# Last round's softmax sums as rows per head, y in two blocks, ring roundings moved to the last layer

## The chip, the cores and the metric

The kernel runs on the 8 NeuronCores of one Trainium2 chip. Two cores share one of the 4 sequences (512 tokens, 256 features) and nothing is sent between them. The metric is the device time of the slowest core in microseconds.

## The reference, cut to what matters

```python
x = L0_attn_x                                                       # (4, 512, 256)
x = x + _L0_attn_ref(_layernorm(x), ...)                            # chunked gated linear attention
x = x + _L0_ffn_ref(_layernorm(x), ...)                             # 8 experts, all computed, weighted
x = x + _L1_attn_ref(_layernorm(x), ...)                            # causal attention, 16 heads of 16, rope
x = x + _L1_ffn_ref(_layernorm(x), ...)                             # 16 experts, top 4, and a shared one

# _L0_attn_ref, end: per head of 32 the output is normalised, gated, projected
o = (o - mu) / jnp.sqrt(var + EPS)
o = jax.nn.silu(g) * o
return o @ Wo
# _L1_attn_ref, end
probs = jax.nn.softmax(scores, axis=-1)
out = jnp.einsum('bhst,bthd->bshd', probs, v).reshape(B, S, KEY_DIM)
return out @ wo + bo + residual
# _L1_ffn_ref, core
h = jax.nn.silu(jnp.einsum('td,edh->teh', xf, w1)) * jnp.einsum('td,edh->teh', xf, w3)
y = jnp.einsum('teh,ehd,te->td', h, w2, cw)
```

## The kernel before, in words

It is written by hand, engine by engine: each engine's program is a list in a fixed order, and semaphores join them. Products run in pairs: a number is rounded to fp32r (`_hi`), the rest is kept (`_lo`), and `mm3` (L77 to L79) makes three products of them. All of it has four stages.

**Linear attention** (`linear_attention`, all 512 tokens on each core, in two halves f of 256 tokens). At its end VectorE makes y = gate times root (`scaled`, L430), ScalarE rounds it (`high`, L323), VectorE takes the rest (`rest`, L434), TensorE projects (`projected`), and VectorE adds to x (`added`, L461). Features lie in KC = 2 blocks of 128 partitions; each of these operations takes both blocks, 512 columns, at once. VectorE's order at the end is scaled(1), added(0), rest(1), and then the statistics (L705) of the next stage's layer norm.

**Experts of layer 0** (`experts`): 16 chunks of weights from a ring of 8 slots. For each chunk the DMA brings `ring_raw`, ScalarE rounds it (`stream.high`, L164), GpSimd takes the rest (`stream.low`, L170, whole or in pieces), and TensorE makes gate, up and down products.

**Attention of layer 1** (`rotary_attention`): each core has NS = 2 tiles of 128 queries. 16 heads go through in NST = 4 rounds t of 4 heads (HPT). Round t has six scores for the maxima (L1489), whose maxima VectorE takes (L1324), the maxima's turning (L1500), six key products (L1513, L1516), exponentials on ScalarE (L1181), weighted values (L1527). Rounds are interleaved by hand. The value projection of tile 3, `values(3, (0,))`, stands behind the second score of round 0. The sums of the weights come as row DH1 = 16 of each head's 32 output rows. In rounds 0 to 2 `sums` (L1537) makes of them a number per token and head, token on the partition, `inverse` inverts these 8 columns (L1346), and `inverses_spread` (L1545) spreads them by products with one inverse row each. In the last round, LAST, which goes by halves of 128 tokens (PARTS), `sums_last` (L1552) makes the sums already spread over 128 partitions, and `inverse_last` inverts all 128 columns (L1356). Then product with o_raw (`scaled_last`, L1362), o_hi on ScalarE, o_lo (GpSimd for the first half, L1129, VectorE for the second, L1367, behind the first half's addition to xo, L1402), and the output projection `projected(k, i)`, round k, half i, three products each.

**Experts of layer 1** (`experts` again, 25 chunks, numbered from CH0): the router's weights are worked out on VectorE (L986 to L1016, then L765 to L769, which gives `x_wx` and is what GpSimd waits for as "routed"), meanwhile TensorE makes gate and up of chunks 0 to 9 (`ahead` = 9). Of the first RING = 8 chunks, ScalarE and GpSimd round 0 to 5 ahead and during attention, 6 and 7 in its rounds 2 and 3, and from 8 on in this stage: 8 and 9 in six pieces ahead of "routed", the others whole behind it. L170 stands for GpSimd's part of all of them.

## Time and profile before

| | |
|---|---|
| median of 3 runs | 244.9 us (244.68 to 244.99) |
| profiled execution's own time | 243.66 us |
| span of its slowest core, core 6 | 241.6 us |
| spans of the eight cores | 239.2 to 241.6 us |
| TensorE products busy | 223.9 us, 93% |
| VectorE, ScalarE, GpSimd busy | 157.9, 127.1, 122.4 us |
| ring_lo on GpSimd (L170) | 101 instructions, 84.7 us |

The profile is of one execution, on its slowest core. Each engine's time is that of its instructions; the idle time before an instruction is put down to what released it. An engine with much busy time need not be the one that is waited for.

### The profile page before, as it was taken

To read this page: it belongs to the slowest core of one execution; us is meant where nothing else is said; L and a number is where in the kernel's file an instruction comes from. 1 tells how busy PE (TensorE), PEld (TensorE's weight loads), DVE (VectorE), ACT (ScalarE), POOL (GpSimd) and SP (SyncE) were. 2 spreads that over 40 slices of the span, in tenths; PEclk is the share of its full clock that TensorE was granted. 3 is DMA by queue.
4 is the path that set the end of the run, shared out by engine and by line. 5 is a ranking of instruction groups with operands and counts; after the bars stand their busy time and mean duration, and the time that the engine had idled before them with its cause. 6 is when DMAs were issued, how large, how long until landed. Compare 5 with 4: busy or idle time off the path is not lost.

```text
span 241.6 us, 4558 instructions; the slowest of 8 cores (239.2 to 241.6 us)
## 1 busy us (share of the span) xinstructions
PE 223.9 (93%) x1619; PEld 183.4 (76%) x1624; DVE 157.9 (65%) x431; ACT 127.1 (53%) x254; POOL 122.4 (51%) x146
## 2 busy tenths in 40 slices
PE   7698998799999999999899889998989999999994
PEld 2677866388788888889688645564758999999984
DVE  3779677858675655535876687883385966445582
ACT  2479874233344436436245257858526539666241
POOL 7408780200999536349100368565513569998100
PEclk9799999999999999999999799999999999999999
DMA  6998000692022324240860000000019704660001
GB/s 141 303 332 269 7 3 0 172 290 72 3 65 87 112 67 129 68 113 19 190 203 0 0 0 4 0 4 1 3 31 293 265 0 132 189 172 36 0 3 43
DMA packets 10166, 23.07 MB, mean 95 GB/s; under 512 B 2080, under 2 KB 3616, under 8 KB 10016
## 3 DMA queue, kind: packets, MB, share of 16 engines
q1 hardware_dynamic: 10144, 22.79, 32.0%
q8 instruction: 13, 0.21, 0.3%
q14 instruction: 9, 0.07, 0.1%
HBM read 22.52 MB, written 0.26 MB: 94 GB/s over the span
## 4 chain that ended last, share of the span: by engine, by line
PE 76%; DVE 13%; ACT 4%; DMA 2%; issue 2%; SPq 1%; POOL 0%; DVEq 0%; ACTq 0%
PE psum L77 20%; PE psum L78 18%; PE psum L79 18%; PE psum L1489 3%; PE psum L1527 2%; DMA con<-in_con 2%; PE psum L1513 2%; DVE psum L1324 2%; PE psum L533 2%; PE psum L1516 1%; PE psum L86 1%; ACT a_q_stack L1169 1%; DVE x_st L705 1%; PE psum L843 1%; PE psum L549 1%
## 5 line engine op out<-in xcount | busy, mean ns | idle before, releaser
L170 POOL TENSOR_TENSOR ring_lo<-ring_raw,ring_hi 128x128 fp32r<-128x128 f32 (+2 forms) x101 | 84.7, 870 | 57.6 <-ACT ring_hi L164 27.9
L77 PE MATMUL psum<-x_xT_hi,ring_hi 128*128 128x256 f32 (+1 forms) x166 | 54.4, 328 | 0.0
L78 PE MATMUL psum<-x_xT_lo,ring_hi 128*128 128x256 f32 (+1 forms) x166 | 53.5, 323 | 0.0
L79 PE MATMUL psum<-x_xT_hi,ring_lo 128*128 128x256 f32 (+1 forms) x166 | 53.5, 322 | 0.0
L751 DVE TENSOR_TENSOR x_gat<-psum,x_sil 128x256 f32<-128x256 f32 (+1 forms) x41 | 21.5, 526 | 30.3 <-PE psum L79 29.8
L164 ACT ACTIVATE ring_hi<-ring_raw 128x768 fp32r<-128x768 f32 x41 | 33.6, 842 | 4.5 <-DMA ring_raw<-in_f 4.5
L671 ACT ACTIVATE x_sil<-psum 128x256 f32<-128x256 f32 (+1 forms) x41 | 18.9, 466 | 32.5 <-PE psum L79 32.5
L79 PEld LDWEIGHTS psum<-x_xT_hi,ring_lo 128*128 128x128 f32 x166 | 31.2, 188 | 2.8
L77 PEld LDWEIGHTS psum<-x_xT_hi,ring_hi 128*128 128x128 f32 x166 | 31.2, 188 | 2.7 <-issue 0.2
L78 PEld LDWEIGHTS psum<-x_xT_lo,ring_hi 128*128 128x128 f32 x166 | 31.3, 188 | 2.2
L77 PE MATMUL psum<-ring_hi,x_h_hi 128*128 128x256 f32 x114 | 32.6, 286 | 0.3 <-DVE x_h_lo L775 0.2
L78 PE MATMUL psum<-ring_lo,x_h_hi 128*128 128x256 f32 x114 | 31.9, 280 | 0.0
L79 PE MATMUL psum<-ring_hi,x_h_lo 128*128 128x256 f32 x114 | 31.8, 279 | 0.0
L692 ACT ACTIVATE x_h_hi<-psum 128x256 fp32r<-128x256 f32 (+1 forms) x38 | 18.0, 473 | 13.5 <-DVE psum L785 13.5
L785 DVE TENSOR_TENSOR psum<-psum,x_gat 128x256 f32<-128x256 f32 (+1 forms) x38 | 20.5, 541 | 5.5 <-remote 2.0
L77 PEld LDWEIGHTS psum<-ring_hi,x_h_hi 128*128 128x128 f32 x114 | 21.4, 188 | 1.8 <-DVE x_h_lo L775 0.9
L78 PEld LDWEIGHTS psum<-ring_lo,x_h_hi 128*128 128x128 f32 x114 | 21.4, 188 | 0.5
L775 DVE TENSOR_TENSOR x_h_lo<-psum,x_h_hi 128x256 fp32r<-128x256 f32 (+1 forms) x38 | 20.1, 528 | 2.4 <-ACT x_h_hi L692 2.0
L79 PEld LDWEIGHTS psum<-ring_hi,x_h_lo 128*128 128x128 f32 x114 | 21.4, 188 | 0.0
L1324 DVE CUSTOM_DVE_ANT_0 psum<-psum,conb 128x512 f32<-128x512 f32 (+1 forms) x32 | 17.3, 578 | 4.7 <-PE psum L1489 4.7
L1181 ACT ACTIVATE a_prob<-psum 128x512 f32<-128x512 f32 x24 | 14.2, 597 | 7.6 <-PE psum L1516 7.5
L1489 PE MATMUL psum<-a_k_stack,a_q_stack 128*128 128x512 f32 (+1 forms) x32 | 10.5, 405 | 2.0 <-ACT a_q_stack L1169 1.7
(314 smaller groups left out, 408.5 us busy)
## 6 DMA issues: line engine op xcount, KB each, us to landing
ring_raw<-in_f SPq DMA_DIRECT2D x41, 384.0 KB, 5.2
l_w_raw<-in_w SPq DMA_DIRECT2D x1, 1024.0 KB, 6.6
l_rope<-in_rope SPq DMA_DIRECT2D x1, 836.5 KB, 10.7
con<-in_con SPq DMA_DIRECT2D x1, 528.5 KB, 7.1
x<-in_x SPq DMA_DIRECT2D x2, 256.0 KB, 3.3
a_w_raw<-in_w SPq DMA_DIRECT2D x1, 512.0 KB, 7.0
l_sel_raw<-in_stack SPq DMA_DIRECT2D x1, 512.0 KB, 7.7
l_wo_raw<-in_wo SPq DMA_DIRECT2D x1, 512.0 KB, 9.2
```

Of the source, the lines that this page charges most:

```text
L77: pe.matmul(out, w_hi, x_hi, start=first, stop=False, skip_group_check=True)
L78: pe.matmul(out, w_hi, x_lo, start=False, stop=False, skip_group_check=True)
L79: return pe.matmul(out, w_lo, x_hi, start=False, stop=last, skip_group_check=True)
L164: act.activation(self.of(c).hi[:, :], self.of(c).raw[:, :], ACT.Copy).then_inc(self.s["high"], 1)
L170: last = pool.tensor_tensor(self.of(c).lo[:, part], self.of(c).raw[:, part], self.of(c).hi[:, part].bitcast(f32), ALU.subtract)
L671: act.activation(sil[c % DEEP][:, :], gate_at(c), ACT.Silu).then_inc(s["silu"], 1)
L692: act.activation(h_hi[c % HB][:, :], h_of(c), ACT.Copy).then_inc(s["h_hi"], 1)
L751: dve.tensor_tensor(gat[c % NG][:, :], up_at(c), sil[c % DEEP][:, :], ALU.mult).then_inc(s["gated"], 1)
L775: dve.tensor_tensor(h_lo[c % HB][:, :], h_of(c), h_hi[c % HB][:, :].bitcast(f32), ALU.subtract).then_inc(s["h_lo"], 1)
L785: dve.tensor_tensor(h_of(c), weights, gat[c % NG][:, :], ALU.mult).then_inc(s["scaled"], 1)
L1324: last = dve.tensor_tensor_reduce(score, score, later, 1.0, -BIG, ALU.add, ALU.max, mx[:, slot, h:h + 1])
L1489: last = pe.matmul(out[:, e, :], q_stack[t % 3][:, h, slot * P:(slot + 1) * P], k_stack[t % 3][:, 0:seen], start=(e == 0), stop=True, skip ...
```

## The change

The last round's sums (`sums_last`) become 4 columns, one per head, with the token on the partition, in the first columns of the same banks. `inverse_last` inverts those 4, and a new `spread_last` spreads them by four one-row products into the columns that `scaled_last` reads. TensorE's order at the end: spread_last and the second sums stand ahead of projected(0, 0), the second spread ahead of projected(0, 1). In the first layer y, y_hi and y_lo go by blocks of 128 features, the projection runs over blocks outside and tiles inside, and rest(1) stands ahead of added(0). `values(3, (0,))` stands ahead of round 0's scores. The roundings of ring chunks 6 and 7 leave attention's rounds: ScalarE does them in the last stage, one rounding behind each gate from chunk 1 on; GpSimd does chunks 6 to 9 in pieces ahead of "routed".

```diff
@@ -319,8 +319,9 @@
             act.activation(rs[:, :, of(f)], lv[:, :, of(f)], ACT.Exp, scale=-0.5).then_inc(s["o_rstd"], 1)
 
         def high(f):
-            act.wait_ge(s["y"], f + 1)
-            act.activation(y_hi[:, :, of(f)], y[:, :, of(f)], ACT.Copy).then_inc(s["y_hi"], 1)
+            for k in range(KC):
+                act.wait_ge(s["y"], KC * f + k + 1)
+                act.activation(y_hi[:, k, of(f)], y[:, k, of(f)], ACT.Copy).then_inc(s["y_hi"], 1)
 
         root(0)
         act.wait_ge(s["o_psum"], NT)
@@ -427,11 +428,13 @@
         def scaled(f):
             dve.wait_ge(s["gated"], f + 1)
             dve.wait_ge(s["o_rstd"], f + 1)
-            dve.tensor_tensor(y[:, :, of(f)], sg[:, :, of(f)], rs[:, :, of(f)], ALU.mult).then_inc(s["y"], 1)
+            for k in range(KC):
+                dve.tensor_tensor(y[:, k, of(f)], sg[:, k, of(f)], rs[:, k, of(f)], ALU.mult).then_inc(s["y"], 1)
 
         def rest(f):
-            dve.wait_ge(s["y_hi"], f + 1)
-            dve.tensor_tensor(y_lo[:, :, of(f)], y[:, :, of(f)], y_hi[:, :, of(f)].bitcast(f32), ALU.subtract).then_inc(s["y_lo"], 1)
+            for k in range(KC):
+                dve.wait_ge(s["y_hi"], KC * f + k + 1)
+                dve.tensor_tensor(y_lo[:, k, of(f)], y[:, k, of(f)], y_hi[:, k, of(f)].bitcast(f32), ALU.subtract).then_inc(s["y_lo"], 1)
 
         masked(0)
         masked(1)
@@ -451,8 +454,8 @@
         gated(1)
         rest(0)
         scaled(1)
+        rest(1)
         added(dve, 0)
-        rest(1)
 
     def added(dve, f):
 
@@ -557,13 +560,13 @@
             last.then_inc(s["var_psum"], 1)
 
         def projected(f):
-            pe.wait_ge(s["y_lo"], f + 1)
             pe.wait_ge(s["wo_lo"], 1)
-            for i in range(CH * f, CH * (f + 1)):
-                for k in range(KC):
+            for k in range(KC):
+                pe.wait_ge(s["y_lo"], KC * f + k + 1)
+                for i in range(CH * f, CH * (f + 1)):
                     tt = slice(i * P, (i + 1) * P)
                     last = mm3(pe, bank(f)[:, (i % CH) * D:(i % CH + 1) * D], y_hi[:, k, tt], y_lo[:, k, tt],
-                               wo.hi[:, k, :], wo.lo[:, k, :], k == 0, k == KC - 1)
+                               wo.hi[:, k, :], wo.lo[:, k, :], k == 0 and i % CH == 0, k == KC - 1)
             last.then_inc(s["wo_psum"], 1)
 
         pe.wait_ge(s["con_in"], 16)
@@ -674,12 +677,10 @@
         for c in early[:1]:
             stream.high(act, first_chunk + c)
         act.preload_act_table_set(SILU_SET)
-        for c in range(DEEP):
+        for c in range(ahead):
             gate(c)
-        for c in early[1:]:
-            stream.high(act, first_chunk + c)
-        for c in range(DEEP, ahead):
-            gate(c)
+            if 1 <= c < len(early):
+                stream.high(act, first_chunk + early[c])
         act.wait_ge(s["wT_psum"], 1)
         act.activation(wT[:, :], bank(7)[0:WR, :].bitcast(bf16)[:, 0:n], ACT.Copy).then_inc(s["wT"], 1)
         for c in range(chunks):
@@ -1061,7 +1062,7 @@
     q_stack = [sb(f"q_stack{i}", [P, HPT, TQ], f32r) for i in range(3)]
     prob = [sb(f"prob{i}", [P, T]) for i in range(NU)]
     mx = sb("mx", [P, NS, HPT])
-    rinv = sb("rinv", [P, TQ])
+    last_inv = sb("last_inv", [P, NS, HPT])
     o_raw, o_t = ([sb(f"{k}{i}", [P, TQ]) for i in range(2)] for k in ("o_raw", "o_t"))
     row_inv = sb("row_inv", [P, NS, HPT])
     o_hi, o_lo = sb("o_hi", [P, NST, TQ], f32r), sb("o_lo", [P, NST, TQ], f32r)
@@ -1072,9 +1073,11 @@
     stacks, misc = bank(1), bank(7)
 
     outs = lambda t, at: bank(0)[:, (t % 2) * TQ + at.start:(t % 2) * TQ + at.stop] if (t, at.start) != (LAST, P) else bank(1)[:, 0:P]
-    sums_at = lambda part: (bank(4) if part == LAST + NS - 1 else misc)[:, PARTS[part][1]]
     row_sums = misc[:, 0:NS * HPT]
     spread_inv = misc[:, TQ:2 * TQ]
+    last_bank = lambda part: bank(4) if part == LAST + NS - 1 else misc
+    last_rows = lambda part: last_bank(part)[:, 0:HPT]
+    last_spread = lambda part: last_bank(part)[:, TQ:TQ + P]
     q_bank = lambda t: misc if t == 0 else stacks
     v_bank = lambda m: bank((0, 6)[m])
     on_act = lambda t: HPT if t == 1 else HPT // 2
@@ -1119,9 +1122,6 @@
             for c in range(CH0 + NEXT + 2 * t - 2, CH0 + NEXT + 2 * t):
                 stream.low(pool, c, 6)
         low(0)
-        pool.wait_ge(s["parts"], NST * TOPS)
-        stream.low(pool, CH0 + NEXT + 4, 6)
-        stream.low(pool, CH0 + NEXT + 5, 6)
         low(1)
         low(2)
         t, at = PARTS[LAST]
@@ -1202,8 +1202,6 @@
             exps(t, 0)
             if t >= 1:
                 finished_raw(t - 1)
-            if t == LAST:
-                stream.high(act, CH0 + RING - 1)
             exps(t, 1)
             exps(t, 2)
             if t + 2 < NST:
@@ -1211,8 +1209,6 @@
             exps(t, 3)
             if t + 2 < NST:
                 q_stacked(t + 2)
-            elif t < LAST:
-                stream.high(act, CH0 + RING - 2)
             exps(t, 4)
             if t >= 2:
                 finished_hi(t - 2)
@@ -1353,13 +1349,13 @@
 
         def inverse_last(part):
             dve.wait_ge(s["sum_psum"], part + 1)
-            dve.reciprocal(rinv[:, PARTS[part][1]], sums_at(part)).then_inc(s["recip"], 1)
+            dve.reciprocal(last_inv[:, part - LAST, :], last_rows(part)).then_inc(s["recip"], 1)
 
         def scaled_last(part):
             t, at = PARTS[part]
-            dve.wait_ge(s["recip"], part + 1)
+            dve.wait_ge(s["inv_psum"], part + 1)
             dve.wait_ge(s["o_lo"], t - 1)
-            dve.tensor_tensor(o_t[t % 2][:, at], o_raw[t % 2][:, at], rinv[:, at], ALU.mult).then_inc(s["o_t"], 1)
+            dve.tensor_tensor(o_t[t % 2][:, at], o_raw[t % 2][:, at], last_spread(part), ALU.mult).then_inc(s["o_t"], 1)
 
         def low_last(part):
             t, at = PARTS[part]
@@ -1549,7 +1545,14 @@
         def sums_last(part):
             pe.wait_ge(s["o_raw"], part + 1)
             pe.wait_ge(s["o_t"], LAST)
-            pe.matmul(sums_at(part), rope[:, R_SUM:R_SUM + P], o_raw[LAST % 2][:, PARTS[part][1]], start=True, stop=True, skip_group_check=True).then_inc(s["sum_psum"], 1)
+            pe.matmul(last_rows(part), o_raw[LAST % 2][:, PARTS[part][1]], rope[:, R_ROW:R_ROW + HPT], start=True, stop=True, skip_group_check=True).then_inc(s["sum_psum"], 1)
+
+        def spread_last(part):
+            pe.wait_ge(s["recip"], part + 1)
+            for h in range(HPT):
+                last = pe.matmul(last_spread(part)[32 * h:32 * h + 32, :], last_inv[:, part - LAST, h:h + 1].broadcast_to([P, 32]), ident,
+                                 start=True, stop=True, tile_position=(0, 32 * h), skip_group_check=True)
+            last.then_inc(s["inv_psum"], 1)
 
         pe.wait_ge(ready["sel"], 1)
         pe.wait_ge(s["rot_lo"], 2)
@@ -1557,11 +1560,10 @@
         values(2)
         pe.wait_ge(s["rot_lo"], 3)
         queries_stacked(0)
+        values(3, (0,))
         for m in range(NU):
             scores(0, m)
-            if m == 1:
-                values(3, (0,))
-            elif m == 2:
+            if m == 2:
                 keys_stacked(1)
             elif m == 3:
                 values(3, (1,))
@@ -1618,9 +1620,11 @@
         weighted(LAST, NT - 1)
         pe.wait_ge(ready["wo"], 1)
         pe.wait_ge(s["max"], NU * NST)
+        spread_last(LAST)
+        sums_last(LAST + 1)
         projected(0, 0)
+        spread_last(LAST + 1)
         projected(0, 1)
-        sums_last(LAST + 1)
         for i in range(NS):
             for k in range(1, LAST):
                 projected(k, i)
@@ -1710,7 +1714,7 @@
                     attention1 = rotary_attention(nc, place, second, x, xo, psum, con, conb, a1, rotary_weights, stream)
             with ExitStack() as place:
                 stream.more(nc, place)
-                experts1 = experts(nc, place, second, "x1", xo, NS, psum, con, conb, stream, CH0, CH1, small[1], E1, top_route, range(RING, 12),
+                experts1 = experts(nc, place, second, "x1", xo, NS, psum, con, conb, stream, CH0, CH1, small[1], E1, top_route, range(RING - 2, 12),
                                    {c - 12: c for c in range(12, CH1)}, 9)
 
         def load_router(sp, layer):
@@ -1771,7 +1775,7 @@
                 pool.wait_ge(stream.s["used"], CH0)
                 attention1["gpsimd"](pool)
                 experts1["gpsimd"](pool)
-                for c in range(CH0 + RING, CH0 + RING + 2):
+                for c in range(CH0 + RING - 2, CH0 + RING + 2):
                     stream.low(pool, c, 6)
                 pool.wait_ge(experts1["routed"], 1)
                 for c in range(CH0 + RING + 2, CH0 + CH1):
```

Three places in the order of instructions. First VectorE at the end of the first layer (a_y, a_y_hi, a_y_lo are y and its two parts, a_sg the gate, x_st the next stage's statistics). Before:

```order
L425 TENSOR_TENSOR a_sg<-psum,a_sg 128x2x256
L430 TENSOR_TENSOR a_y<-a_sg,a_rs 128x2x256
L425 TENSOR_TENSOR a_sg<-psum,a_sg 128x2x256
L434 TENSOR_TENSOR a_y_lo<-a_y,a_y_hi 128x2x256
L430 TENSOR_TENSOR a_y<-a_sg,a_rs 128x2x256
L461 TENSOR_TENSOR x<-x,psum 128x512
L434 TENSOR_TENSOR a_y_lo<-a_y,a_y_hi 128x2x256
L705 BN_STATS x_st<-x 128x6 x2
```

and now:

```order
L426 TENSOR_TENSOR a_sg<-psum,a_sg 128x2x256
L432 TENSOR_TENSOR a_y<-a_sg,a_rs 128x256 x2
L426 TENSOR_TENSOR a_sg<-psum,a_sg 128x2x256
L437 TENSOR_TENSOR a_y_lo<-a_y,a_y_hi 128x256 x2
L432 TENSOR_TENSOR a_y<-a_sg,a_rs 128x256 x2
L437 TENSOR_TENSOR a_y_lo<-a_y,a_y_hi 128x256 x2
L464 TENSOR_TENSOR x<-x,psum 128x512
L706 BN_STATS x_st<-x 128x6 x2
```

The rest of the second half moved ahead of the addition to x, and each step on y is two instructions.

Second, TensorE at the end of attention's last round (a_prob are the exponentials, a_o_raw the outputs before division, l_rope holds constants, l_wo the output weights, a_last_inv the inverses). Before:

```order
L1527 MATMUL psum<-a_prob,l_vs 32x128 x20
L1552 MATMUL psum<-a_o_raw,l_rope 128x128
L1527 MATMUL psum<-a_prob,l_vs 32x128 x4
L77 MATMUL psum<-l_wo_hi,a_o_hi 128x256
L78 MATMUL psum<-l_wo_lo,a_o_hi 128x256
L79 MATMUL psum<-l_wo_hi,a_o_lo 128x256
L77 MATMUL psum<-l_wo_hi,a_o_hi 128x256
L78 MATMUL psum<-l_wo_lo,a_o_hi 128x256
L79 MATMUL psum<-l_wo_hi,a_o_lo 128x256
L1552 MATMUL psum<-a_o_raw,l_rope 128x128
```

and now:

```order
L1523 MATMUL psum<-a_prob,l_vs 32x128 x20
L1548 MATMUL psum<-l_rope,a_o_raw 128x4
L1523 MATMUL psum<-a_prob,l_vs 32x128 x4
L1553 MATMUL psum<-con,a_last_inv 32x128 x4
L1548 MATMUL psum<-l_rope,a_o_raw 128x4
L77 MATMUL psum<-l_wo_hi,a_o_hi 128x256
L78 MATMUL psum<-l_wo_lo,a_o_hi 128x256
L79 MATMUL psum<-l_wo_hi,a_o_lo 128x256
L1553 MATMUL psum<-con,a_last_inv 32x128 x4
L77 MATMUL psum<-l_wo_hi,a_o_hi 128x256
```

The second sums stand ahead of the first projected product, and two spreads of four products each are new.

Third, ScalarE at the start of the last stage (x_ez is the router's exponential, x_sil the activated gate, ring_hi a rounded chunk). Before:

```order
L978 ACTIVATE x_ez<-psum 128x32
L164 ACTIVATE ring_hi<-ring_raw 128x768
L676 ACT_TABLE_LOAD
L671 ACTIVATE x_sil<-psum 128x256 x4
L164 ACTIVATE ring_hi<-ring_raw 128x768 x3
L671 ACTIVATE x_sil<-psum 128x256 x5
L684 ACTIVATE x_wT<-psum 128x256
```

and now:

```order
L979 ACTIVATE x_ez<-psum 128x32
L164 ACTIVATE ring_hi<-ring_raw 128x768
L679 ACT_TABLE_LOAD
L674 ACTIVATE x_sil<-psum 128x256 x2
L164 ACTIVATE ring_hi<-ring_raw 128x768
L674 ACTIVATE x_sil<-psum 128x256
L164 ACTIVATE ring_hi<-ring_raw 128x768
L674 ACTIVATE x_sil<-psum 128x256
```

Two more roundings stand here, chunks 6 and 7; the row of GpSimd's pieces ahead of "routed" grew from 12 to 24, and 12 left attention.

## Rows read from the trace of the kernel before

**Rows 1.** The page: the chain that ended last, shares of the span by engine
```profile
PE 76%; DVE 13%; ACT 4%; DMA 2%; issue 2%; SPq 1%; POOL 0%; DVEq 0%; ACTq 0%
```

**Rows 2.** The list of cores: the profiled core
```profile
core 6: 241.6 us, clock 0.984
```

**Rows 3.** Timeline, end of the first layer: start us, us, engine, line, out<-in
```profile
38.43 0.69 DVE L430 TENSOR_TENSOR a_y<-a_sg,a_rs 128x512 f32<-128x512 f32 x1 [0.98 <-ACT a_rs L319]
...
39.15 0.63 ACT L323 ACTIVATE a_y_hi<-a_y 128x512 fp32r<-128x512 f32 x1 [0.83 <-DVE a_y L430]
...
39.82 0.69 DVE L434 TENSOR_TENSOR a_y_lo<-a_y,a_y_hi 128x512 fp32r<-128x512 f32 x1
...
40.43 0.75 DVE L705 BATCH_NORM_STATS2 x_st<-x 128x6 f32<-128x256 f32 x2
...
42.75 0.69 DVE L461 TENSOR_TENSOR x<-x,psum 128x512 f32<-128x512 f32 x1
```

**Rows 4.** Timeline: a copy of 256 columns on ScalarE
```profile
131.11 0.42 ACT L1160 ACTIVATE a_qrot_hi<-a_qrot 128x256 fp32r<-128x256 f32 x1 [1.69 <-DVE a_qrot L1303]
```

**Rows 5.** Timeline of core 4, round 0: scores, first maximum, maxima turned
```profile
132.74 0.73 PE L1489 MATMUL psum<-a_k_stack,a_q_stack 128*128 128x512 f32 x2 [0.93 <-ACT a_q_stack L1169]
...
133.89 0.14 DVE L1324 DVE_READ_ACCUMULATOR2_ANT a_mx<- 128x1 f32 x1
...
134.29 0.39 PE L1489 MATMUL psum<-a_k_stack,a_q_stack 128*128 128x512 f32 x1
...
139.40 0.38 PE L1500 MATMUL psum<-con,l_mparts 128*128 128x128 f32 x2
```

**Rows 6.** Timeline of core 6: first scores, maxima turned
```profile
133.71 0.73 PE L1489 MATMUL psum<-a_k_stack,a_q_stack 128*128 128x512 f32 x2 [0.93 <-ACT a_q_stack L1169]
...
141.50 0.38 PE L1500 MATMUL psum<-con,l_mparts 128*128 128x128 f32 x2
```

**Rows 7.** Timeline, last round and output projection, by engine
```profile
173.53 0.43 PE L1527 MATMUL psum<-a_prob,l_vs 128*32 128x128 f32 x8
...
173.88 0.38 PE L77 MATMUL psum<-l_wo_hi,a_o_hi 128*128 128x256 f32 x1
...
174.68 0.38 PE L1552 MATMUL psum<-a_o_raw,l_rope 128*128 128x128 f32 x2
...
175.85 0.19 PEld L77 LDWEIGHTS psum<-l_wo_hi,a_o_hi 128*128 128x128 f32 x1 [0.29 <-POOL a_o_lo L1129]
...
174.02 0.28 ACT L1188 ACTIVATE a_o_raw<-psum 128x128 f32<-128x128 f32 x1 [0.24 <-PE psum L1527]
...
169.81 0.21 DVE L1346 RECIPROCAL a_row_inv<-psum 128x8 f32<-128x8 f32 x1 [0.80 <-PE psum L1537]
...
173.63 0.96 DVE L1356 RECIPROCAL a_rinv<-psum 128x128 f32<-128x128 f32 x1 [2.23 <-PE psum L1552]
...
177.85 0.42 DVE L1402 TENSOR_TENSOR xo<-xo,psum 128x256 f32<-128x256 f32 x1
```

**Rows 8.** Timeline, start of the last expert layer: GpSimd, VectorE, TensorE
```profile
185.27 2.56 POOL L170 TENSOR_TENSOR ring_lo<-ring_raw,ring_hi 128x128 fp32r<-128x128 f32 x6 [8.99 <-ACT ring_hi L164]
...
190.44 3.46 POOL L170 TENSOR_TENSOR ring_lo<-ring_raw,ring_hi 128x128 fp32r<-128x128 f32 x6 [2.61 <-ACT ring_hi L164]
...
196.10 21.97 POOL L170 TENSOR_TENSOR ring_lo<-ring_raw,ring_hi 128x768 fp32r<-128x768 f32 x12 [2.20 <-DVE x_wx L769]
...
186.24 0.38 DVE L994 TENSOR_TENSOR x_gsame<-x_gsame,e_side 128x32 f32<-128x32 f32 x1
...
195.84 0.18 DVE L769 CAST x_wx<-x_rest 128x32 bf16<-128x32 f32 x1
...
196.29 0.28 PE L77 MATMUL psum<-x_xT_hi,ring_hi 128*128 128x256 f32 x1
...
198.00 0.38 PE L77 MATMUL psum<-x_xT_hi,ring_hi 128*128 128x256 f32 x1
...
199.67 0.39 PE L77 MATMUL psum<-ring_hi,x_h_hi 128*128 128x256 f32 x1
```


## The prediction

> **What bounds the kernel now.** The page's chain of work that ended last comes first: three quarters of it is TensorE [rows 1], so a step counts only where TensorE stands still, or gets more to do. The list of cores comes next: the profiled core is the slowest, and its mean granted clock, 0.984, is below full speed [rows 2]. Then I read the timeline of each place that the diff touches and looked there for the wait that ends last. There are four places.
>
> **1. y by blocks (end of the first layer).** The reader is to see that VectorE sets the pace [rows 3]. y of the second half runs 38.43 to 39.12, y_hi on ScalarE 39.15 to 39.78, the first half's x is added meanwhile, y_lo starts at 39.82, the statistics at 40.43. The second half of x is added at 42.75 only, behind those statistics and the roots. TensorE's last product for it is long done by then, so starting that product earlier is worth nothing, and only the statistics' start counts. Now two operations of 256 columns replace one of 512. One takes 0.42 on ScalarE [rows 4] and as much on VectorE (xo's addition, [rows 7]) against 0.63 and 0.69, and the next may start 0.08 before the end of the one in front (39.82 + 0.69 against 40.43) [rows 3], so block 1 follows block 0 by 0.34. y: 38.43 and 38.77, done at 39.19. y_hi: 38.89 to 39.31, then 39.23 to 39.65. y_lo: 39.35 and 39.69. x now stands behind both: 40.03 to 40.72. The statistics need that x and start 0.04 behind its end, at 40.76 instead of 40.43. **+0.33.** Before, y_lo stood between x and its statistics and hid the end of x. If they could follow by the 0.61 from one start to the next, it is +0.21; with 0.42 for each start-to-start step, +0.45. The first half's product starts some 0.3 earlier, and nothing waits for it.
>
> **2. The values' product ahead of the scores.** On an undisturbed core the first two scores of round 0 start at 132.74 after 0.93 idle, the third at 134.29, and the turning of the maxima at 139.40 [rows 5]. The moved five products stand between the second and the third; they take 0.82 at most (133.47 to 134.29), and fit the hole. But the third score then waits for the first maximum, read out at 133.89 + 0.14 = 134.03, and starts at 134.09, 0.20 earlier than now. Behind a wait its weights are not loaded ahead, which costs 0.11 to the next product (in the six that run from 173.88 to 174.68 [rows 7] the first takes 0.22, the others 0.12). So the keys are stacked 0.09 earlier: **−0.09**. The bounds are 0 and, on the profiled core, −1.2: there the same stretch took 141.50 − 133.71 = 7.79 [rows 6] against 139.40 − 132.74 = 6.66 [rows 5], 1.13 more at the lower clock. I take −0.09, since a core without a drop sets the limit.
>
> **3. The last round's sums.** Before, the first part goes: sums, a reciprocal of 128 columns at 173.63, 0.96 long, VectorE's product right behind at 174.62, o_hi, o_lo, and TensorE goes on at 175.85, after 0.29 without a load [rows 7]. Now the reciprocal has 4 columns; that of 8 took 0.21 [rows 7]. The reciprocal is done at about 173.65. TensorE cannot use it yet: the last weighted products run from 173.53 to 173.88 [rows 7]. Four one-row products (8 records, as those: 0.36) last to 174.24, VectorE's product starts at 174.38 instead of 174.62, and o_lo is there at 175.61. That is 0.24 earlier. But now TensorE's own work ends last. From 173.88, in start-to-start times: spread 0.36; a wait to 174.33 for the second o_raw (174.02 + 0.28); sums 0.22; projected(0,0) 0.35 (six products take 0.80 with the switch at either end, so 0.12 each); a wait to 175.00 for the second inverse, 0.10; spread 0.36; projected(0,1) 0.35; then three times 0.35 for slot 0: 176.76. Before, the same point was 176.20 (175.85 + 0.35). xo's first addition waits for it, o_lo of the second part stands behind that on VectorE, and the last projected products behind that, as before. So xo's second addition moves from 177.85 [rows 7] to 178.41: **+0.56**. Each reciprocal gives back 0.75, but two spreads of 0.36 and two new waits, all on TensorE, cost more than the idle time that TensorE had. Bounds: 8 records without the switch's idle, 0.28, make it +0.40; 0.1 more at each of two changes of operand +0.76.
>
> **4. Ring roundings later.** In rounds 2 and 3 two ring_hi of 0.85 leave ScalarE and twelve pieces of ring_lo leave GpSimd. In the list of waits none of TensorE's in those rounds names them; its pauses there name VectorE's maxima and inverses, so this is worth 0 (ScalarE is at most 0.85 sooner, and waits for TensorE's keys again one step later). GpSimd pays later. Before, it had two chunks to do ahead of the routing: 185.27 to 187.83, then 190.44 to 193.90, and from 196.10 on 1.84 a chunk [rows 8]. Now it has four. Six pieces take 2.56 undisturbed, but 3.46 beside the router's large comparisons on VectorE, 0.45 for each that it meets; and VectorE pays too: L994 took 0.38 between pieces, L769, of the same size, 0.18 with GpSimd idle [rows 8]. Worked through: chunk 6 185.27 to 187.83, chunk 7 from 188.06; 18 pieces of 0.43 are 7.74, and four comparisons at 0.48 make 1.9: done at 197.7. The router's end, 196.02 before, falls behind four comparisons delayed by 0.2 each and six small operations delayed by 0.2 each, to 198.0. Chunk 9 is wanted at 196.29 [rows 8] and comes 1.4 late; chunk 10, which starts behind the routing, comes at 198.05 + 1.84 = 199.89, wanted at 198.00. TensorE resumes 1.94 late; the 0.2 that it waited for x_h_lo at 199.67 [rows 8] vanishes in that: **+1.7**. From there GpSimd's 1.84 is below TensorE's 2.1 a chunk, so the loss is neither regained nor grown. Lower end: no more meetings than the 0.9 of the second chunk before, +0.35. Upper end: +1.94.
>
> What GpSimd and VectorE do to each other is row first: 3.46 against 2.56 [rows 8]. The Trainium skill, SBUF — State Buffer, section Who interferes with whom, says that a VectorE instruction with two SBUF inputs takes turns with a GpSimd instruction that reads SBUF, each blocking the other for its whole length, and that a reduction never does. By that rule the comparisons of the router all meet the moved pieces, and the fourth term is the 1.7 above; were there no such turns, GpSimd would be done at 195.8 and the term would be 0.
>
> **Sum.** 0.33 − 0.09 + 0.56 + 1.7 = +2.5 us. Against the profiled execution's own 243.66 that is 246.2; the median of the runs shown, 244.9, lies 1.24 above it, so the forecast is **247.4 us**. A measurement of this kernel can tell about 0.2%, 0.49 us, from no change.
>
> **The rivals.**
> GpSimd keeps up: the pieces slip between VectorE's operations and the fourth term is 0.35. For it speaks that chunk 8's pieces kept 2.56 [rows 8]; against it the 3.46 of the next. 0.33 − 0.09 + 0.40 + 0.35 = +1.0: 245.9.
> One more clock drop: y's second product may start 0.74 earlier (39.35 + 0.42 against 39.82 + 0.69) and the statistics come 0.33 later, so TensorE's hole ahead of the next layer grows by some 1.1. A drop costs 1.13 (7.79 against 6.66): 248.5.
> The two cancel: GpSimd keeps up, and the drop behind the scores' hole does not come back: +1.0 − 1.13: 244.8, no change.
> Faster: the clock. The time is that of the slowest core, and the slowest core is one that dropped behind the 0.93 hole [rows 2, 6]. The moved product fills that hole. If the slowest core of a usual execution drops there and stays low for three times as long, 3.4 us come back: 247.4 − 3.4 = 244.0. It decides from 3.0 us on. For it: the usual execution is 1.24 slower than the profiled one. Against it: a new wait of 0.6 opens right behind, and the mean clock of 0.984 leaves little for such a length [rows 2].
> That the change doesn't do what it says gets no chance: the order of the instructions shows all four parts.
>
> **How the numbers follow.** The forecast's case has 0.56, GpSimd keeping up 0.16, one more drop 0.08: all three slower by over 0.49, together 0.80. The cancelling case 0.10 is within, and the clock 0.10 faster. The range reaches from the fourth term's lower end with half a drop given back, 245.9 − 0.6 = 245.3, to one more drop, 248.5; it leaves out the last two cases.
>
> **What would show it.** y_lo's last block ends near 40.1 and the first statistics start 0.3 later against y's start. The scores' wait is gone and a new one of 0.6 stands ahead of the third. In the last round TensorE never waits for GpSimd's o_lo, and from its first one-row product to xo's second addition nearly all is products. In the last layer TensorE waits over a microsecond on ring_lo ahead of chunks 9 and 10, the ring_lo pieces run without a pause from chunk 7 on, and the router's small operations take 0.38 where they took 0.19. I am wrong if no ring_lo wait appears there: then the fourth term, two thirds of the sum, is gone.

## The result, and the profile after

The changed kernel takes 246.91 us (median of 9 runs, 245.52 to 247.06), the kernel before 244.76 (9 runs, 243.57 to 244.99): a ratio of 1.0077 (95% interval 1.0056 to 1.0098), slower, by less than 1%. The profiled execution takes 245.84 us with a span of 243.6; of before it was 243.66 with 241.6 [rows 2]. The forecast was 247.4, in a range of 245.3 to 248.5.

Clock first: the list of cores of the changed kernel.

```profile
core 4: 242.9 us, clock 1.000
...
core 6: 243.6 us, clock 0.993
```

Core 4 went from 239.2 us at a clock of 1.000 to 242.9, so 3.7 longer (0.84 of it ahead of y, which starts at 37.52 and 38.36 on that core; TensorE's waits for loads at the start differ from execution to execution, on core 6 for example 2.0 and 2.7 us for the constants); the slowest core only 2.0. The rest is read stage by stage on core 6, each time against an event in the same stage.

**y by blocks**, timeline of VectorE [rows 3]:

```profile
39.03 0.76 DVE L432 TENSOR_TENSOR a_y<-a_sg,a_rs 128x256 f32<-128x256 f32 x2 [1.03 <-ACT a_rs L319]
39.94 0.76 DVE L437 TENSOR_TENSOR a_y_lo<-a_y,a_y_hi 128x256 fp32r<-128x256 f32 x2
40.62 0.68 DVE L464 TENSOR_TENSOR x<-x,psum 128x512 f32<-128x512 f32 x1
41.33 0.75 DVE L706 BATCH_NORM_STATS2 x_st<-x 128x6 f32<-128x256 f32 x2
```

From y's start to the statistics 2.30, before 40.43 − 38.43 = 2.00: **+0.30**. x's addition now ends 0.03 ahead of them, nothing hides it.

**Values ahead of the scores**, timeline of TensorE [rows 5, 6]:

```profile
134.63 0.73 PE L1485 MATMUL psum<-a_k_stack,a_q_stack 128*128 128x512 f32 x2
135.98 0.50 PE L1485 MATMUL psum<-a_k_stack,a_q_stack 128*128 128x512 f32 x1 [0.62 <-DVE a_mx L1320]
...
141.20 0.38 PE L1496 MATMUL psum<-con,l_mparts 128*128 128x128 f32 x2
```

The 0.93 of idle time ahead of the scores is gone, a wait of 0.62 stands behind two of them. Scores to the turning of the maxima: 6.57, before 6.66 on an undisturbed core, **−0.09**, and 7.79 on core 6, which ran part of it at half clock.

**Last round** [rows 7]:

```profile
173.25 0.43 PE L1523 MATMUL psum<-a_prob,l_vs 128*32 128x128 f32 x8
173.25 0.18 DVE L1352 RECIPROCAL a_last_inv<-psum 128x4 f32<-128x4 f32 x1 [2.12 <-PE psum L1548]
173.58 0.42 PE L1553 MATMUL psum<-con,a_last_inv 128*32 128x128 f32 x8
...
174.07 0.39 PE L1548 MATMUL psum<-l_rope,a_o_raw 128*128 128x4 f32 x2
...
174.84 0.43 PE L1553 MATMUL psum<-con,a_last_inv 128*32 128x128 f32 x8
...
175.20 0.39 PE L77 MATMUL psum<-l_wo_hi,a_o_hi 128*128 128x256 f32 x1
...
178.27 0.42 DVE L1398 TENSOR_TENSOR xo<-xo,psum 128x256 f32<-128x256 f32 x1
```

From the last weighted products to xo's second addition 5.02, before 177.85 − 173.53 = 4.32: **+0.70**. (Each spread is four products with weights of 128x32, one column of inverses repeated 32 times; the "one-row products" of the prediction are these.) The reciprocal shrank from 0.96 to 0.18, and TensorE never waits for GpSimd's o_lo; its own two spreads fill the time.

**Last expert layer** [rows 8]. Two lines of the kernel before, the router's exponential on ScalarE and the first large comparison on VectorE:

```profile
184.26 0.20 ACT L978 ACTIVATE x_ez<-psum 128x32 f32<-128x32 f32 x1 [0.93 <-PE psum L851]
...
188.69 0.68 DVE L1003 TENSOR_TENSOR x_less<-x_ms 128x512 f32<-128x512 f32 x1
```

Now, ScalarE, GpSimd, VectorE, TensorE:

```profile
184.69 0.20 ACT L979 ACTIVATE x_ez<-psum 128x32 f32<-128x32 f32 x1 [0.93 <-PE psum L852]
...
185.70 12.08 POOL L170 TENSOR_TENSOR ring_lo<-ring_raw,ring_hi 128x128 fp32r<-128x128 f32 x24 [9.98 <-ACT ring_hi L164]
198.34 5.47 POOL L170 TENSOR_TENSOR ring_lo<-ring_raw,ring_hi 128x768 fp32r<-128x768 f32 x3 [0.56 <-DVE x_wx L770]
...
189.29 0.96 DVE L1004 TENSOR_TENSOR x_less<-x_ms 128x512 f32<-128x512 f32 x1
...
194.07 0.68 DVE L1011 TENSOR_REDUCE x_rank<-x_less 128x32 f32<-128x512 f32 x1
...
197.45 0.37 DVE L768 CAST x_wx<-x_rest 128x32 bf16<-128x32 f32 x1
197.85 0.19 DVE L769 TENSOR_TENSOR x_rest<-x_rest,x_wx 128x32 f32<-128x32 f32 x1
...
191.73 0.36 PE L77 MATMUL psum<-x_xT_hi,ring_hi 128*128 128x256 f32 x1 [0.60 <-DVE x_gat L752]
...
197.84 0.38 PE L77 MATMUL psum<-x_xT_hi,ring_hi 128*128 128x256 f32 x1 [0.23 <-POOL ring_lo L170]
...
200.22 0.39 PE L77 MATMUL psum<-x_xT_hi,ring_hi 128*128 128x256 f32 x1 [0.41 <-POOL ring_lo L170]
...
201.73 0.28 PE L77 MATMUL psum<-ring_hi,x_h_hi 128*128 128x256 f32 x1
```

The router's x_ez is at 184.26 before and 184.69 now. The stage so starts 0.43 later. The first down product behind chunk 10's gate and up went from 199.67 to 201.73, less 0.43: **+1.63**. The 24 pieces need 12.08 instead of the 10.24 of four undisturbed 2.56; the four large comparisons take 0.90 to 0.96, where before three took 0.68 and the last 0.92; small operations take 0.36 to 0.39 beside a piece and 0.19 without one, and the reduction keeps its 0.68. VectorE runs without a pause from 185.02 to the x_gat that TensorE waits for at 191.73, so the two roundings more on ScalarE are not what holds it back.

In sum 0.30 − 0.09 + 0.70 + 1.63 = 2.54 us at full clock. The medians differ by 2.15: something is given back. Core 4, at full clock in both, is 2.9 longer behind y's start and has none of it.

**How the experiments are read.** "At full clock" below is the mean span of all cores, over all executions of one kernel, whose mean clock is 0.999 or more, with their number. It leaves out what a lower clock costs, and it is compared within one group of runs that shared a chip: e1 to e4, e5 to e9, and e10 to e13. A core "drops" where its granted clock falls to half for a few us. Shares of cores below 0.989, those that dropped most, are of the cores at 0.975 or more. In the first group most executions had dies at a granted clock of 0.81 for a long stretch, so no medians are read from it, and such executions stand in the medians of the other groups but not in their ratios.

### The profile page after: what moved, and what is told of

It is laid out like the page before. It is cut to its first block, busy times and chain, and to the rows that moved or that the text cites. A ratio compares the mean times of both kernels' runs of the same rounds, so it can differ in the third digit from the quotient of the medians.

```text
span 243.5 us, 4600 instructions; the slowest of 8 cores (242.7 to 243.6 us)
## 1 busy us (share of the span) xinstructions
PE 224.0 (92%) x1640; PEld 182.4 (75%) x1640; DVE 158.4 (65%) x435; ACT 127.7 (52%) x256; POOL 123.1 (51%) x146
## 4 chain that ended last, share of the span: by engine, by line
PE 69%; DVE 18%; ACT 5%; issue 3%; DMA 3%; POOL 1%; SPq 1%; DVEq 0%; ACTq 0%
PE psum L77 17%; PE psum L78 16%; PE psum L79 16%; PE psum L1523 3%; DMA con<-in_con 3%; PE psum L1485 3%; DVE psum L1320 2%; PE psum L1509 2%; PE psum L536 2%; PE psum L1512 1%; PE psum L86 1%; DVE x_st L706 1%; PE psum L559 1%; PE psum L476 1%; DVE x_gat L752 1%
## 5 line engine op out<-in xcount | busy, mean ns | idle before, releaser
L86 PE MATMUL psum<-conb 128*128 128x512 bf16 (+1 forms) x38 | 10.1, 377 | 2.2 <-DVE x_st L706 1.5
```

## The experiments

| run | at full clock, us (cores) | before, same group | median, us; ratio, 95% interval |
|---|---|---|---|
| e1_ring | 241.28 (9) | 239.59 (8) | |
| e2_sums | 240.43 (4) | 239.59 | |
| e3_y | 239.97 (3) | 239.59 | |
| e4_values | 239.48 (6) | 239.59 | |
| e5_low_first | 240.34 (23) | 239.85 (64) | 245.37; 1.0019, 1.0000 to 1.0038 |
| e7_one_moved | 240.65 (14) | 239.85 | 245.86; 1.0035, 1.0016 to 1.0054 |
| e8_whole | none | 239.85 | 251.33; 1.0286, 1.0266 to 1.0305 |
| e9_best | 240.43 (29) | 239.85 | 244.21; 0.9972, 0.9950 to 0.9994 |
| e10_change | 242.78 (15) | 240.05 (34) | 246.62; 1.0068, 1.0046 to 1.0091 |
| e11_values | 239.97 (19) | 240.05 | 243.59; 0.9941, 0.9921 to 0.9960 |
| e12_values_y | 240.02 (19) | 240.05 | 243.94; 0.9967, 0.9949 to 0.9986 |
| e13_no_ring | 241.27 (35) | 240.05 | 245.30; 1.0011, 0.9996 to 1.0025 |

### One part at a time

Each of these four is the kernel before with the lines of one part of the diff.

**e1_ring.** 

> The kernel before with the ring roundings moved and nothing else. Theory (GpSimd has four chunks instead of two ahead of the routing, and the moved pieces and the router's comparisons lengthen each other): +1.6 us in the median, the two waits for ring_lo ahead of chunks 9 and 10 in the last layer are there, and the comparisons of the router take 0.9 instead of 0.7. Rival A (in the changed kernel the router met the pieces only because the three other parts shifted it): +0.35 or less and no wait over 0.5. Rival B (moving the roundings out of rounds 2 and 3 gives something back there): under +1.3, with the stretch from the turning of the maxima to the last round's sums shorter by 0.3 or more.

**e2_sums.** 

> The kernel before with the last round's sums as rows per head and nothing else. Theory (TensorE's own work ends last, two spreads and the waits around them): +0.7 us, xo's second addition 5.0 behind the start of the last weighted products instead of 4.3. Rival (the last round is partly covered by what follows, since the next layer's statistics of slot 0 also wait for other work): +0.2 or less although the last round itself is 0.7 longer.

**e3_y.** 

> The kernel before with y by blocks and nothing else. Theory (x's addition stands behind both y_lo blocks and its end shows ahead of the statistics): +0.3 us, statistics 2.30 behind y's start instead of 2.00. Rival (the first half's product is earlier and takes the clock with it, so a core drops its clock ahead of the next layer): +1.1 or more, with a lower granted clock on the slowest core.

**e4_values.** 

> The kernel before with the values' product ahead of the scores and nothing else. Theory (undisturbed cores set the limit): -0.1 us, not to be told from no change. Rival (the slowest core is mostly one that dropped its clock behind the idle time ahead of the scores, and the drop goes): -0.7 to -1.2, and no core with a stretch from the scores to the turning of the maxima of over 7.2.

At full clock: +1.69, +0.84, +0.38, −0.11, together 2.80. The whole change (e10_change) is +2.73. Only 4 and 3 cores stand behind the middle two, and a single core's span scatters by some 0.4; the stage readings 0.70 and 0.30 are the firmer ones. The theories of e1_ring and e2_sums hold, their rivals fall: in e1_ring, on core 0 at clock 0.999, the four comparisons take 0.90 to 0.97, and TensorE waits 0.6 in two waits for ring_lo and 0.6 in one for x_gat; in e2_sums xo's second addition stands 5.02 to 5.03 behind the weighted products on cores 2 and 3. In e3_y no core dropped its clock ahead of the next layer; the low clocks of that run lie elsewhere (below). e4_values had one core in 18 with a clock below 0.989, where before had 13 in 30: the hint that led to e11_values. One core of its profiled execution, core 5, dropped at the scores all the same.

### Is the router or GpSimd's queue the bound?

**e7_one_moved:** one chunk's roundings moved instead of two. Against e1_ring, cut:

```diff
+        pool.wait_ge(s["parts"], NST * TOPS)
+        stream.low(pool, CH0 + NEXT + 4, 6)
...
+            elif t < LAST:
+                stream.high(act, CH0 + RING - 2)
...
-                for c in range(CH0 + RING - 2, CH0 + RING + 2):
+                for c in range(CH0 + RING - 1, CH0 + RING + 2):
```

> The kernel before with the roundings of one chunk moved instead of two (three chunks on GpSimd ahead of the routing). On cores with clock 1.0, before is 239.6 and both moved 241.3. Theory (GpSimd's queue alone sets the arrival of chunks 8 to 10, each moved chunk costs 3.0 of it, and the routing at 196.0 is the other bound): GpSimd is done at about 194.9 and ready at the routing, so what is left is the router's own delay, three comparisons of 0.2: +0.4 to +0.7, 240.0 to 240.3, and no wait for ring_lo over 0.7. Rival (each chunk moved costs the same): +0.85, 240.45.

+0.80, half of e1_ring's 1.69: the rival's number, not mine. The timeline of core 4 (clock 1.000), GpSimd and the last two operations of the routing, tells why:

```profile
183.14 9.58 POOL L170 TENSOR_TENSOR ring_lo<-ring_raw,ring_hi 128x128 fp32r<-128x128 f32 x18 [8.98 <-ACT ring_hi L164]
...
194.67 0.18 DVE L767 CAST x_wx<-x_rest 128x32 bf16<-128x32 f32 x1
...
194.93 7.28 POOL L170 TENSOR_TENSOR ring_lo<-ring_raw,ring_hi 128x768 fp32r<-128x768 f32 x4 [2.21 <-DVE x_wx L767]
```

GpSimd is done at 192.72 and then stands still for 2.21, as in the kernel before (2.20 [rows 8]). So its queue isn't the limit. What moved is the routing: from x_ez at 182.13 to its end at 194.85 are 12.72, on the same core before 182.13 to 193.90, 11.77, and in e1_ring 13.57. Each moved chunk costs the router on VectorE 0.9, and chunk 10, whose rounding starts only behind the routing, cannot be there earlier than 1.84 behind it.

**e8_whole:** as e1_ring, the four chunks in one piece each.

```diff
                 for c in range(CH0 + RING - 2, CH0 + RING + 2):
-                    stream.low(pool, c, 6)
+                    stream.low(pool, c)
```

> Both chunks' roundings moved as in e1_ring, but the four chunks ahead of the routing rounded in one piece each on GpSimd instead of six. Theory (GpSimd and VectorE take turns at SBUF, an instruction at a time): a comparison of the router that meets a piece waits for all of it, so one or more of them take over 2.0 instead of 0.7 to 0.95; GpSimd, with four waits instead of twenty-four, is done before 195.5 instead of 197.8, and the time lies under e1_ring's by 0.5 or more: 240.8 or less on cores with clock 1.0. Rival A (they share bandwidth and stretch each other in proportion): no comparison over 1.2, GpSimd done at 195 or before. Rival B (the pieces cost what they cost, contention plays no part): the comparisons keep 0.68 and the time is 239.9 or less.

Timeline of core 0, GpSimd, VectorE, TensorE:

```profile
186.26 5.38 POOL L170 TENSOR_TENSOR ring_lo<-ring_raw,ring_hi 128x768 fp32r<-128x768 f32 x3 [0.86 <-ACT ring_hi L164]
...
186.26 0.17 DVE L995 TENSOR_SCALAR x_gm<-x_grank 128x8 f32<-128x8 f32 x1
186.46 1.69 DVE L996 TENSOR_SCALAR x_pen<-x_gm 128x8 f32<-128x8 f32 x1
188.19 1.75 DVE L997 TENSOR_TENSOR x_ms<-x_sc,x_gm 128x32 f32<-128x32 f32 x1
189.97 1.73 DVE L998 TENSOR_TENSOR x_ms<-x_ms,x_pen 128x32 f32<-128x32 f32 x1
...
192.07 0.68 DVE L1001 TENSOR_TENSOR x_less<-x_ms 128x512 f32<-128x512 f32 x1
...
192.30 0.55 PE L77 MATMUL psum<-x_xT_hi,ring_hi 128*128 128x256 f32 x1 [4.80 <-DVE x_gat L749]
```

Taking turns is shown in the plainest way: operations of 0.19 take 1.7 beside pieces of 1.79 (5.38 / 3), the pieces stay as long as undisturbed ones, and the comparison behind them is back to 0.68. Had both stretched in proportion, the pieces would be longer too, so that rival falls. But of what was written down ahead of the run two signs missed: no comparison met a piece, so none took over 2.0, since the pieces were over by then, and the time went up by 2.9%, where I expected it below e1_ring's. The three short operations stood ahead of x_gat on VectorE, TensorE waited 4.80 for that on this core, and ran part of the next microseconds at half clock (granted 0.76 from 190 to 194, 0.82 from 194 to 198). The routing ended 16.60 behind x_ez instead of 11.77. GpSimd was done at 191.64, and TensorE waited for none of its pieces. What the Trainium skill says (SBUF — State Buffer, Who interferes with whom: who comes first holds the shared ports for a whole instruction, the other is blocked) the trace agrees with; the length of GpSimd's instruction is the price that VectorE pays for each one it meets.

### The order on VectorE in the last round

**e5_low_first:** e2_sums, with

```diff
-        added(dve, 0)
         low_last(LAST + 1)
+        added(dve, 0)
```

> The kernel before with the last round's sums alone (as in e2_sums), and VectorE's last o_lo (low_last) put ahead of xo's first addition. Read on cores with a granted clock of 1.0, where before is 239.6 and e2_sums 240.4. Theory (of the 0.7 to 0.8 that the sums cost, the last wait of TensorE, for an o_lo that stands behind the addition on VectorE, is 0.6 late for no reason of its own): the last projected products follow slot 0's without a wait, and the time is that of before or 0.1 above it: 239.6 to 239.8. Rival (TensorE's own work sets the end already): 240.2 or more.

+0.49 at full clock: the rival; the theory falls. TensorE's last wait was 0.16 long in the changed kernel and not 0.6, as I had counted it. Without it, timeline of core 4:

```profile
172.76 0.43 PE L1529 MATMUL psum<-a_prob,l_vs 128*32 128x128 f32 x8
...
176.97 0.28 PE L77 MATMUL psum<-l_wo_hi,a_o_hi 128*128 128x256 f32 x1
...
177.66 0.41 DVE L1404 TENSOR_TENSOR xo<-xo,psum 128x256 f32<-128x256 f32 x1
```

4.90 from the weighted products to the second addition, before 4.32, in the change 5.02. So 0.58 is TensorE's own work, and no order on VectorE takes it away.

**e9_best:** the three parts other than the ring roundings, with both orders on VectorE mended.

```diff
-        rest(1)
         added(dve, 0)
+        rest(1)
...
-        added(dve, 0)
         low_last(LAST + 1)
+        added(dve, 0)
```

> The three other parts together without the ring roundings, with both orders on VectorE mended: low_last ahead of xo's first addition, and x's addition ahead of y_lo of the second half, as before the change. Theory (each part's loss is one operation standing in the wrong place on VectorE): on cores with clock 1.0 239.5 or less (before 239.6), and the median of undisturbed executions 0.0 to 0.8 below before, since the drop of the clock behind the scores' idle time comes less often. Rival (the parts cost by themselves): 240.2 or more.

+0.58 at full clock, so the theory falls there and the sums cost by themselves, and yet its median is 0.28% below before. Of its cores 6 in 94 had a clock below 0.989, of before in the same group 65 in 218.

### Who sets the time: the clock of the slowest core

**e10_change:** the changed kernel again. 

> The changed kernel once more, beside the three that follow, for the median and for many cores' spans and clocks on one chip. Theory (the parts add up on a core at full clock, 0.3 to 0.4 + 0.7 + 1.7 - 0.1; the slowest core gains by fewer drops of the clock behind the scores' idle time): cores with clock 1.0 at 242.6 against 239.85 of before, +2.7 to +3.0, while the medians differ by 2.0 to 2.3 only. Rival (no effect of the clock, the parts are smaller together than one by one): cores with clock 1.0 at 242.0, and the share of cores with a clock under 0.989 the same as before, 0.3.

242.78 against 240.05 at full clock, +2.73, as the theory says. The medians differ by 1.60 only, less than the 2.0 to 2.3 expected, and 10 of 48 cores are below 0.989, where before has 72 of 196.

**e11_values:** the kernel before with only the following, the same kernel as e4_values:

```diff
+        values(3, (0,))
         for m in range(NU):
             scores(0, m)
-            if m == 1:
-                values(3, (0,))
-            elif m == 2:
+            if m == 2:
```

> The kernel before with the values' product ahead of the scores alone, as in e4_values, now beside executions without a lasting throttle. Theory (that product fills the idle time behind which cores drop their clock; of 18 cores in e4_values one had dropped, of 216 of before 78): cores with clock 1.0 at 239.7, share of cores under 0.989 at most 0.12, slowest core 241.0 to 242.0, median 0.5 to 1.3 below before. Rival (the drops came from the chip's state and not from the idle time): share 0.3, median 0.1 below before.

In this group before has cores at three levels: clock near 1.0 with 240.05 us (34 cores), near 0.992 with 241.07 (71), near 0.985 with 242.49 (69). Its slowest core is nearly always one below 0.989 (in 22 of 23 executions), though only 72 of all 196 cores are. In e11_values 2 of 58 are. At full clock e11_values gains 0.08; its median is 1.43 us below before, a little more than expected. By the ratio that is 0.59%, and the fastest version of this study.

Where the drops are, the granted clock by windows shows. Core 2 of e10_change (span 244.4), core 3 of e7_one_moved (243.7) and core 6 of the kernel before (241.6), two stretches each (the column behind POOL's count is the clock):

```profile
8.00:15.00 7.00, 6.18 (x28) 6.11 (x29) 4.21 (x14) 3.33 (x6) 3.21 (x4) 0.51 0.91 269
134.00:141.00 7.00, 5.44 (x28) 3.67 (x26) 5.30 (x18) 3.58 (x8) 2.36 (x1) 1.00 0.00 0
```
```profile
8.00:15.00 7.00, 5.40 (x35) 4.65 (x36) 5.77 (x17) 3.87 (x8) 3.20 (x4) 1.00 0.98 302
134.00:141.00 7.00, 7.00 (x23) 5.08 (x21) 3.87 (x13) 2.44 (x6) 0.75 (x1) 0.52 0.00 0
```
```profile
8.00:15.00 7.00, 6.49 (x35) 6.06 (x36) 4.87 (x13) 3.59 (x8) 3.26 (x4) 0.76 1.02 322
134.00:141.00 7.00, 6.19 (x24) 4.65 (x25) 4.91 (x18) 2.74 (x6) 0.85 (x2) 0.76 0.00 0
```

There are two places: the start, where TensorE has waited for loads (2.8 us for the constants on core 2, 2.0 on core 6), and the first scores, behind the idle 0.93. A clock of 0.5 there is the 1.2 GHz level. With the values' product in its old place, 21 of the 56 cores in seven profiled executions (before, e1_ring, e2_sums, e3_y, e5_low_first, e7_one_moved, e8_whole) dropped in the second; with it ahead of the scores 4 of 56 (the change twice, e4_values, e9_best, e11_values to e13_no_ring). The drop at the start comes with either order, and twice as long on some cores, as on core 2 above: so the changed kernel still has slow cores. Why it has more of them than e11_values (10 in 48, 2 in 58) stays open. So does what in the new order keeps the clock up: the 0.93 of idle time goes, but a wait of 0.62 opens behind two scores, and no run takes the two apart.

### The remaining two

**e12_values_y:** values ahead, y by blocks, x's addition left ahead of the second half's y_lo. 

> The values' product ahead of the scores, and y by blocks with x's addition left ahead of the second half's y_lo. Theory (in e9_best this order took the second addition of x 4.27 behind y's start, against 4.32 before and 4.63 in the change): cores with clock 1.0 within 0.1 of e11_values, and its median as that one's. Rival (the earlier product of y changes the clock ahead of the next layer, or the two smaller steps cost elsewhere): 0.3 or more above e11_values.

At full clock it equals e11_values (240.02, 239.97), so y by blocks costs nothing in that order. The median is 0.35 above, which is the rival's size, with intervals that overlap and 10 of 94 cores below 0.989 against 2 of 58: whether that is more than the drops' chance stays open.

**e13_no_ring:** the change without the ring roundings' part. 

> The changed kernel with the ring roundings back in rounds 2 and 3 of attention; the other three parts stay. Theory (the parts add up): cores with clock 1.0 at 240.7 to 240.9, that is 1.7 to 1.9 below e10_change, no wait for ring_lo over 0.3 in the last layer, median 244.5 to 245.0. Rival (with the last round 0.7 longer the roundings in attention would have been hidden or paid for anyway): less than 1.3 below e10_change.

241.27, 0.4 above what I expected, and 1.51 below e10_change: between theory and rival. The median, 245.30, is 0.3 above the expected range too. The three other parts together cost 1.22 here, where the single runs add up to 1.11 and the stage readings to 0.91. On its cores 2 and 4, both at clock 1.000, TensorE waits for no ring_lo at all in that stage. The ring part costs 1.5 to 1.7.

## Why the prediction was right, and where not

- **y by blocks:** +0.33 said, +0.30 measured in the stage, by the mechanism named: x's end is no longer hidden. e12_values_y, which hides it again, costs nothing.
- **Last round:** the mechanism held, TensorE's own work ends last. The term was mis-sized, 0.56 for 0.70. Up to the second spread I had 1.47 from the weighted products and it was 1.59; from projected(0,1) to the end of slot 0 I put four times 0.35, and it took 1.54 (175.20 to 176.74), mostly since the first product behind a spread takes 0.22 instead of 0.12. Together that is 0.26 too little; 0.11 of it cancels, because the same point before stood at 176.31 and not at 176.20: there too the first product, at 175.85, takes 0.22 (the next one starts at 176.07). My upper bound of 0.76 had room for this.
- **Ring roundings:** +1.7 said, +1.63 in the stage, 1.51 and 1.69 in two comparisons. Less the 0.43 by which this stage starts later, the pieces ended at 197.35 (197.7 said) and the routing at 197.83 (198.0 said). But one step was wrong: of the over 1 us that TensorE should wait for ring_lo only 0.64 is there. The first 0.72 is lost at 191.73 already, behind an x_gat that the slowed comparisons held back on VectorE. The term was worked out from the end of the routing, 198.05 + 1.84, and e7_one_moved bears that out: the routing, through the time that VectorE loses, is the bound, and not GpSimd's queue, which I had named in the theories of e1_ring and e7_one_moved.
- **Values:** −0.09 at full clock was right, −0.08 and −0.11 in two runs. The step "I take −0.09, since a core without a drop sets the limit" was wrong. The core that sets the time is one that has dropped, and this part takes most of its drops at the scores away: −1.43 in the median of e11_values. The rival that called this the clock's gain had the mechanism and too high a price (3.4).
- **Sum:** at full clock +2.5 said, +2.73 measured; in the medians +2.15, and +1.60 in e10_change's group. 2.73 − 1.60 = 1.1 is what the clock gives back in that group, which my sum left out. The drop that another rival put ahead of the next layer's statistics did not come, although TensorE's idle time there grew from 0.73 to 1.49. So the absolute forecast, 247.4 for 246.91, is closer than its terms deserve, and that is in part luck: parts that cost 0.2 more at full clock and a clock that gives back 0.4 to 1.1 stand against each other.

## What to carry to other kernels

Where the slowest of eight cores sets the time, read the spans at full clock and the share of cores that dropped apart: a change can lose on the first and gain on the second, and one small group of products moved into an idle stretch ahead of a chain was worth 1.4 us here without shortening that chain. Work moved on GpSimd is to be priced by what VectorE is doing beside it, in VectorE's time, and kept in short pieces there. A shorter reciprocal gains nothing once the products that spread it stand on the engine that then ends last.

## Not expected of the hardware

- A short VectorE operation can take nine times as long beside GpSimd (x_ms 0.19 to 1.75), while GpSimd's own instruction of 128x768 (1.79) isn't lengthened; one with a single input takes as long (x_pen, 1.69).
- What drops of TensorE's clock cost can be read off the mean clock: cores of before are 1.0 us slower at 0.992 and 2.4 at 0.985. In the profiled execution the first is one drop (cores 3 and 5) and the second two (core 6). Which cores drop differs from execution to execution of one program.
